# Value phase of the four-group deformable layer: the stores of the value image in two DMAs per chunk, pixel column outermost

**Profiler page.** The page is one execution under the profiler, slowest core; times in us unless marked ns, Lnnn a source line. Parts: engine busy times, 40 slices in busy tenths (PEclk is TensorE's granted clock), DMA queues, the critical chain, the costliest instruction groups (busy, mean ns, idle before and its releaser), DMA issues. The chain is left out here.

```text
span 4751.9 us, 94471 instructions
## 1 busy us (share of the span) xinstructions
PE 3758.3 (79%) x27577; PEld 3096.0 (65%) x27577; DVE 2590.7 (55%) x6540; ACT 1738.1 (37%) x4716; POOL 2042.5 (43%) x2520
## 2 busy tenths in 40 slices
PE   6999898999899765888836887777773788777777
PEld 3857564676756455878824776777772477777777
DVE  4535323344522214656614668777772466877777
ACT  3434321343322112444423444444442344444444
POOL 1312100221200112323214777777771477777776
PEclk9999756999965877989968898989886889988998
DMA  2000102000000422434467887999996788799997
GB/s 84 0 1 0 36 0 71 1 0 1 0 1 5 134 80 90 131 118 125 132 190 224 298 295 274 331 333 333 330 327 189 233 291 301 284 341 336 341 342 289
DMA packets 331554, 818.51 MB, mean 172 GB/s; under 512 B 37655, under 2 KB 134199, under 8 KB 330831
## 3 DMA queue, kind: packets, MB, share of 16 engines
q0 software_dynamic: 168192, 612.44, 35.9%
q1 hardware_dynamic: 154211, 194.94, 13.4%
q10 hardware_dynamic: 8940, 8.53, 0.6%
HBM read 735.98 MB, written 79.81 MB: 172 GB/s over the span
## 5 line engine op out<-in xcount | busy, mean ns | idle before, releaser
L1098 POOL DMA_INDIRECT v2a_arena<-table_v,v2a_idx_now x576 | 722.1, 1254 | 227.2 <-issue 118.3
L1098 POOL DMA_INDIRECT v2b_arena<-table_v,v2b_idx_now x576 | 716.2, 1243 | 219.0 <-issue 118.6
L1297 DVE SCALAR_TENSOR_TENSOR v2b_val<-v2b_arena,v2b_wt_now,v2b_val 128x256 f32<-128x256 f32 x1728 | 698.5, 479 | 175.9 <-ACT v2b_val L1170 169.1
L1297 DVE SCALAR_TENSOR_TENSOR v2a_val<-v2a_arena,v2a_wt_now,v2a_val 128x256 f32<-128x256 f32 x1728 | 698.7, 479 | 174.5 <-ACT v2a_val L1170 171.8
L1253 PE MATMUL v2b_banks<-v2b_val_t,v2b_w_tap 128*128 128x128 f32 x4608 | 629.4, 290 | 7.5 <-ACT v2b_val_t L1179 7.4
L1253 PE MATMUL v2a_banks<-v2a_val_t,v2a_w_tap 128*128 128x128 f32 x4608 | 630.6, 290 | 4.5 <-ACT v2a_val_t L1179 4.5
L1253 PEld LDWEIGHTS v2a_banks<-v2a_val_t,v2a_w_tap 128*128 128x128 f32 x4608 | 595.9, 207 | 8.5 <-ACT v2a_val_t L1179 6.4
L1253 PEld LDWEIGHTS v2b_banks<-v2b_val_t,v2b_w_tap 128*128 128x128 f32 x4608 | 593.2, 206 | 12.3 <-ACT v2b_val_t L1179 10.0
L1865 DVE TENSOR_REDUCE att_neg_max<-att_banks 128x1 f32<-128x308 f32 (+2 forms) x428 | 226.9, 530 | 520.5 <-PE att_banks L1747 503.1
L1592 POOL COPY att_v_now<-att_area 96x308 f32 (+2 forms) x164 | 77.1, 470 | 999.4 <-PE att_banks L1747 715.7
L1666 ACT ACTIVATE att_prob<-att_banks,att_neg_max 128x240 f32<-128x240 f32 (+2 forms) x556 | 270.1, 489 | 447.3 <-DVE att_neg_max L1865 447.2
(11 more groups left out here) (252 smaller groups left out, 5632.9 us busy)
## 6 DMA issues: line engine op xcount, KB each, us to landing
v_got<-values_v SPq DMA_DIRECT2D x512, 100.0 KB
att_area<-in_x SPq DMA_DIRECT2D x32, 512.0 KB, 4.8
v2a_xc<-x SPq DMA_DIRECT2D x32, 512.0 KB, 5.6
table_v<-v2a_tok SPq DMA_DIRECT2D x64, 256.0 KB, 4.0
v2b_xc<-x SPq DMA_DIRECT2D x32, 512.0 KB, 5.9
table_v<-v2b_tok SPq DMA_DIRECT2D x64, 256.0 KB, 4.0
v2a_arena<-table_v,v2a_idx_now POOLq DMA_INDIRECT x576, 6.0
v2b_arena<-table_v,v2b_idx_now POOLq DMA_INDIRECT x576, 6.2
```

Source lines behind the costliest of these rows:

```text
L1098: nc.gpsimd.indirect_dma_start(got[:, s, t], None, elements, bass.IndirectOffsetOnAxis(idx_now[:, q, t:t + 1], 0)).then_inc(gathered[s][t ...
L1297: nc.vector.scalar_tensor_tensor(val[:, s, t], got[:, s, t, C * j:C * j + C], wt_now[:, q, t, j:j + 1], val[:, s, t], ALU.mult, ALU.add).t ...
```

**Starting point.**

| | us |
|---|---|
| measured time, median of 3 (lowest to highest) | 4752.94 (4751.21 to 4762.57) |
| the profiled execution's own time | 4753.54 |
| its span in the profile | 4751.9 |
| first and last start of the bias add into `tok` (line 839) | 1624.3, 1796.1 |
| first and last issue of a store of `tok` (line 721, 64 issues of 128 KB) | 1625.9, 1807.1 |
| the flag of the block's end is written (line 853) | 1803.65 |
| stores of 256 KB in the later layers, issue to landing, median | 4.0 |

**Task.**

```python
x = (2, 256, 64, 64)                                # batch, channels, rows, columns
xn = (x - mean) / sqrt(var + eps)
value = einsum('nchw,cd->nhwd', xn, w_value) + b_value
om    = einsum('nchw,cd->nhwd', xn, w_om) + b_om    # offsets and masks
...
w = where(valid, wy * wx, 0.0) * mask               # four corners of nine taps
out = out + einsum('nglk,nglkc->nglc', w, value_at(idx))
```

**Change tried.**

`tok` is stored in two DMAs per chunk, one for each of the two image rows that share a pair (`yy`). Each takes 64 partitions with all four pairs, 256 KB. Its outermost dimension is the 64 pixel columns, then four image rows two apart, then 256 channels. Before, each of four DMAs took all 128 partitions and one pair, 128 KB, with two image rows outermost, then 64 columns. The number of bytes and the pieces of 1 KB in DRAM are the same. SyncE's loop over the two images is unrolled, and the count that is waited for follows the number of stores.

```diff
-        STORED = 16 * TPC
+        STORED = 16 * (P // W)
...
                 def store(b, i, v):
                     u, c = v % 2, ACU * i + v
                     sp.wait_ge(sem["tok_done"], done(NCHUNK * b + c, 2))
-                    for q in range(TPC):
-                        dst = values[bass.ds(b, 1), bass.ds(ROWS * c + REACH + P // W * q, P // W), REACH:REACH + W, :]
-                        sp.dma_start(dst.rearrange("a y x c -> (a y) x c"), tok[:, u, q]).then_inc(tok_stored[u], 16)
-
-
-                with sp.Fori(0, B) as b, sp.Fori(0, NCHUNK // ACU) as i:
-                    for v in range(ACU):
-                        store(b, i, v)
+                    for yy in range(P // W):
+                        dst = values[b, bass.ds(ROWS * c + REACH + yy, ROWS - 1), REACH:REACH + W, :]
+                        dst = dst.rearrange("y x c -> x y c")[:, 0:ROWS - 1:P // W, :]
+                        sp.dma_start(dst, tok[W * yy:W * yy + W, u]).then_inc(tok_stored[u], 16)
+
+                for b in range(B):
+                    with sp.Fori(0, NCHUNK // ACU) as i:
+                        for v in range(ACU):
+                            store(b, i, v)
```

**Predicted.** It took the value phase to be bound by its stores, then by TensorE. Savings of 88 us in the phase and 12 us at its end, together 100 us, less 5 us for a lower clock, gave 4658 us, between 4640 and 4686.

**After the run.** Run time went down by 2.3%.

The changed kernel takes 4649.85 us (median of 4, 4641.51 to 4651.05), the kernel before 4754.81 us beside it: a ratio of 0.9773 with a 95% interval of 0.9756 to 0.979, faster by 105 us. The profiled execution took 4649.3 us, its span is 4647.6 us.

The account below looks back on a forecast made before the run.

Parts of the forecast that it names:

- slow stores bound the value phase: Value phase: VectorE idles 142.5 us for stores, which move 50 GB/s at a DMA share of 0.14, 2.2 of 16 engines.
- Two terms of the sum: Value phase 88 us less (15 intervals, 84 us in place of 171.8); at its end some 12 us less.
- 5 us to be given back in the second half: Dense second half: 5 us taken off the 100 us saving for a lower clock.
- 64 columns outermost should use all engines: Value-phase stores: use all engines and land well before `tok` is wanted again, two chunks later.
- The next bound: Value phase with fast stores: TensorE bounds it, with hardly a gap, at an estimated 5.6 us a chunk.
- The interval of a chunk: Value phase: 5.6 us estimated per chunk, against 5.24 us in the first chunks and 7.2 us at the old clock.
- a clock a little below full: TensorE in the value phase: clock near full, hence 5.6 us; at the old mean clock, 4677 us.
- The end of the phase: Last bias add to second half, 23 us before: flag there after 7.7 us, so some 12 us go.
- one of two forms of the theory: Store engines: loose form, any large outermost count uses nearly all; sharp form, the number of engines must divide that count.

**Why the prediction was right.**

The kernel takes 4649.85 us, 8 us under the forecast of 4658 us and inside its range of 4640 to 4686 us. The direction and the main steps were right: slow stores bound the value phase, and TensorE does once they are fast. Two terms of the sum were a little small, and a third, 5 us to be given back in the second half, failed.

**The main cause.** The value phase was bound by its stores, and each old store ran on two of 16 DMA engines because its outermost dimension counts 2. The trace of before shows stores alone at 50 GB/s and a DMA share of 0.14, so the 8.39 MB of the value image need some 168 us, and VectorE idled 142.5 us for them. After the change the stores land in 3.2 us and nobody waits for them. With four stores of the old size per chunk, but 64 columns outermost, the kernel took 4653.5 us. With the changed stores cut into 62 and 2 columns it took 4759.1 us at a share of 0.14 again; cut into 60 and 4 columns it took 4648.8 us. The prediction had said only that 64 columns outermost should use all engines; the runs make it sharper. What counts isn't how large the outermost count is but how it divides: 62 is as bad as 2. If a store has one small packet for each engine that it uses, the traces' counts of packets under 512 B (37655 before, 38039 with the change, for instance) fit, to the packet, 2 engines for an outermost count of 2 or 62, 15 for 60, 4 for 4 and 16 for 64. This agrees with the Trainium skill, page "DMA: Bandwidth & Descriptors", section "Why a DMA increments its semaphore by 16 and not by 1": the number of engines is the largest up to 16 that divides the slowest dimension of both sides. Worked out from that rule of the Trainium skill, 64 gives 16 engines, 60 gives 15, 62 and 2 give 2.

**Why several stores in flight do not help each other.** The prediction left this open. After the last old store was issued at 1807.1, the rest took until about 1818 at 48 GB/s; that is some 500 KB, about four stores not yet landed, and still a share of 0.14. With half of the old stores issued by ScalarE's queue the kernel took 4761.5 us, and the share was 0.14 still. They all stand on the same two engines. The same page of the Trainium skill says of SyncE's and ScalarE's queues that a DMA takes the lowest-numbered engines; the runs show that they are the same for both queues, not which.

**The next bound.** It was to be TensorE, and is: busy 78.3 of the 78.4 us from the first to the last start of the bias add. The interval of a chunk was put at 5.6 us, between the 5.24 us of the first chunks and 7.2 us of those that followed an idle stretch. It measured 78.4 / 15 = 5.23 us, so the phase shrank by 93.4 us where the sum had 88. The prediction had left room for a clock a little below full, and it was full.

How that goes together: in the old phase TensorE waited for VectorE before 12 of the 16 chunks, and its value matmuls then mostly took 5.1 to 6.5 us a chunk; without gaps they take 3.64 us. One such chunk of the kernel before, after a wait of 6.3 us (window, length, busy us and instructions of TensorE, its weight load, VectorE, ScalarE and GpSimd, PEclk, DMA share, GB/s):

```profile
1681.40:1684.00 2.60, 2.60 (x6) 2.13 (x7) 0.34 (x1) 0.00 (x0) 0.00 (x0) 0.50 0.13 49
1684.00:1686.80 2.80, 2.80 (x11) 2.34 (x10) 0.00 (x0) 0.00 (x0) 0.00 (x0) 0.78 0.14 48
1686.80:1688.70 1.90, 1.90 (x17) 1.75 (x15) 0.00 (x0) 0.00 (x0) 0.00 (x0) 1.00 0.13 48
```

The granted clock is half at first, and full in the last line, where the offsets' matmuls run. From the first to the last bias add TensorE was busy 103.5 us before and 78.3 us after for the same number of matmuls, and idle 68.3 us before (53.4 in those 12 waits, 14.9 at the end, when its matmuls were done) and 0.1 us after. So of the 93.4 us some 25 are TensorE's clock and 68 its idle time. This is a division of TensorE's own time: had its matmuls stayed as slow as they were, the phase without gaps would have taken 103.5 us and not 78.4. While the stores were the bound, a faster clock alone would have gained next to nothing; that is argued from the waits, and no run shows it.

**The end of the phase.** From the last bias add to the start of the second half, 23.0 us became 9.4 us, 13.6 us less, where 12 had been forecast. The store drain is off the path; what remains is the reduction of the offsets to the flag, written at 1709.3, and the change of blocks.

**What is given back later.** Five us were taken off for a lower clock in the dense second half. That step failed: the second half of the layer takes 576.4 us after and 576.7 us before, both at a clock of 0.94. The time from the start of the second half to the end of the kernel is nonetheless 3.6 us longer (2936.4 against 2932.8), most of it in the last layer, 1155.0 against 1150.0 us. No run shows that the change does this. The same time is 2932.6 us (cut at 62) and 2942.0 us (two queues) in kernels with slow stores, and 2940.7 us (four stores, columns outermost) and 2936.3 us (cut at 60) in kernels with fast ones. That it comes near the 5 us is luck. Altogether 107.9 us up to the second half (93.4, 13.6 and 0.9 by which the phase began earlier), less 3.6 us, is the 104.3 us between the spans; the forecast had 95.

**What to carry to other kernels.**

When a stream of transfers is on the path, read the DMA share of a stretch in which only it runs, and multiply by 16. A number near 2 that stayed the same with more transfers in flight, and from another queue, was here the mark of a shape that confines its transfers to two engines. Then look at the outermost count on both sides and how it divides: 64 and 60 were equally fast here, and a large but awkward count such as 62 is as bad as 2; by the rule above a multiple of 16 uses all engines. To size the gain, take the time of the next engine and not the wait that goes: VectorE's 142.5 us of waiting became 93.4 us in the phase, since TensorE needs 78.4 us for its work. And where the wait also left gaps on TensorE, its matmuls may get faster too: here its granted clock rose from 0.80 to 1.00 once it had no gap.

**What the runs showed that was not expected.**

The prediction held only that 64 columns outermost would use all engines. That 62 outermost columns reach no more than 2 rows do came out in the runs alone, where it was one of two forms of the theory; two columns more or less decide 110 us of 4759. And the share of the gain that is TensorE's clock, about 25 of 105 us, does not stand in the waits: TensorE's idle time in the old phase was 68 us, and 93.4 us were gained.
